# Single-column modulation matmuls, block-wise weight unpacking, and a later second half of the first norm in a fused AdaLN transformer block

## The diff under test

The scope is the start, the last units of the last pair, and the 4-bit weights.

- Modulation columns: a 512-feature vector was made as a row (4 products of one stationary column with 512 moving columns), copied out by ScalarE and turned into columns by TensorE. It is now made as columns directly: 16 products with a 128x128 block of wmod stationary and silu(c) as one moving column. The second gate goes from columns to rows through a diagonal matrix.
- In the last pair the three vectors are computed in units 13, 14 and 15 rather than all in unit 15, from three 1 MB loads rather than twelve of 256 KB.
- At the start: the second half of the first norm is moved behind three projections, the first projection begins per 128-feature block, the clamp of the first gate comes later, and the projection of q's second half stands ahead of the first scores.
- 4-bit weights: the features are taken in an interleaved order, so that the packed words are loaded for 64 rows twice, not 16 rows eight times for each of four blocks; the unpacking's first operation is now four of 128x128.
- In the last unit VectorE's and ScalarE's orders change; GpSimd's order does not.

```diff
 TensorE, start
-                    for k in range(KT):
-                        ins = pe.matmul(ps[0:1, 4 + j, :], silu_c[:, k:k + 1], wmod[:, j, k, :],
-                                        start=(k == 0), stop=(k == KT - 1))
-                    ins.then_inc(mod_row_done, 1)
...
+            def modulation_column(j, blocks, w, bank):
+
+                for f in range(KT):
+                    for k in range(KT):
+                        ins = pe.matmul(ps[:, bank, j * KT + f:j * KT + f + 1], blocks(w[:, j, k, :])[:, f, :],
+                                        silu_c[:, k:k + 1], start=(k == 0), stop=(k == KT - 1))
+                return ins
...
             transpose_rows(0)
-            pe.wait_ge(cols_ready, 1)
-            transpose_rows(1)
...
-            wait_h(0, 0)
             pe.wait_ge(ln_f_done, KT)
-            project(0, "q", A, 0, 0)
+            first_projection()
             project(0, "q", A, 1, 0)
             project(0, "q", A, 2, 0)
+            transpose_rows(1)
             modulation_rows()
             pe.wait_ge(ln_f_done, 2 * KT)
             project(0, "q", A, 3, 0)
             project(0, "k", A, 0, 0)
             bound_sum(0, Y_BANK)
+            wait_h(0, 1)
+            project(0, "q", A, 0, 1)
             pe.wait_ge(gate_row, 1)
             for g in range(G):
                 score(0, 0, g)
-            wait_h(0, 1)
-            project(0, "q", A, 0, 1)
 TensorE, last units
+                    if final and n == UNITS - 3:
+                        second_columns(0, 4, cols2_done)
+                    if final and n == UNITS - 2:
+                        second_columns(1, 3, cols2_done)
                     attend(it, n)
...
-                    second_modulation_rows()
+                    second_columns(2, 5, gate_col_done)
                     output_product(it, n - 1)
-                    second_modulation()
+                    gate_rows()
+
+                    pe.wait_ge(s_biased, PAIRS * HEADS)
                     second_transposes(0, (0, 1))
 VectorE, last unit
                     out_lo(it, n - 1)
+                    second_columns()
+                    gate_diagonal()
                     dequantise_gu(0, 0)
-                    dequantise_gu(0, 1)
                     add_product(it, n - 1, final)
-                    second_columns()
                     split_rows(1, 0, ln_f2)
                     split_rows(1, 1, ln_f2)
-                    dequantise_gu(1, 0)
+                    dequantise_gu(0, 1)
                     out_lo(it, n)
                     split_rows(1, 2, ln_f2)
                     split_rows(1, 3, ln_f2)
                     add_product(it, n, final)
+                    dequantise_gu(1, 0)
                     dequantise_gu(1, 1)
 ScalarE, last unit
-                hi_weights(0, 0)
-                hi_weights(0, 1)
...
                 second_norm(0)
                 second_norm(1)
+                hi_weights(0, 0)
...
+            hi_weights(0, 1)
             second_norm(2)
             second_norm(3)
             hi_weights(1, 0)
```

More of the change, by code:

```diff
@@ L174, in loads_in, with in_blocks @@
     return [r for r in range(NU + 4) if load_unit(r) == n]
+def in_blocks(ap):
+    return ap.rearrange("p (a f) -> p f a", f=KT)
 def width_of(c):
@@ L211, in build @@
     shifts = place("shifts", [P, 1 + PACK], I32)
+    gu_shifts = place("gu_shifts", [P, KT], I32)
     neg_half = place("neg_half", [P, NT], F32)
@@ L263, in build @@
     assert at[0] <= (nc.sbuf_usable_end() if callable(nc.sbuf_usable_end) else nc.sbuf_usable_end), at[0]
-    at[0] = base
+    at[0] = rows_at
     wmod = place("wmod", [P, 3, KT, H], F32)
@@ L273, in build @@
     g_tmp = place("g_tmp", [P, 2, H], F32)
-    mod_rows = place("mod_rows", [1, 2, H], F32)
     assert at[0] <= ring_at
     wmod2 = place("wmod2", [P, 3, KT, H], F32, h_at)
-    mod_rows2 = place("mod_rows2", [1, 3, H], F32, h_at + 3 * KT * H * 4)
+    gate_diag = place("gate_diag", [P, KT, P], F32, h_at + 3 * KT * H * 4)
     xn2 = [place(f"xn2_{t}", [P, H], F32, q_lo_at + t * S * 4 if t < NT // 2 else k_at + (t - NT // 2) * H * 4)
@@ L294, in build @@
     at[0] = ring_at
-    s4 = place("s4", [P, 2, 2, KT, P], F16)
-    z4 = place("z4", [P, 2, 2, KT, P], F16)
+    s4 = place("s4", [P, 2, 2, P], F16)
+    z4 = place("z4", [P, 2, 2, P], F16)
     nib = place("nib", [P, KT * P], I32)
@@ L302, in build @@
     at[0] = wo_raw_at
-    q4 = place("q4", [P, 2, 2, KT, P], I32)
+    q4 = place("q4", [P, 2, 2, P], I32)
+    at[0] = wo_raw_at + G * H * 4
     act2 = place("act2", [P, 2, HALF], F32)
@@ L397, in build @@
     z1_ready = sem("z1_ready")
+    shifts_ready = sem("shifts_ready")
     z1_stored = sem("z1_stored")
@@ L403, in build @@
     xn2_turned = sem("xn2_turned")
-    row2_done = sem("row2_done")
-    row2_moved = sem("row2_moved")
+    gate_col_done = sem("gate_col_done")
+    gate_diag_ready = sem("gate_diag_ready")
     cols2_done = sem("cols2_done")
@@ L530, in _, with load_wmod2 @@
                 turn(0, 0, g)
+            def load_wmod2(j, m):
+                sp.dma_start(wmod2[:, j, :, :], wm[:, m, :, :]).then_inc(mod_loaded[m], 16)
             def store_z1():
@@ L541, in load_gu @@
                 cols = bass.ds(c * P, width)
-                for k in range(KT):
[L543 to L548, removed]
-                             ).then_inc(gu_loaded[par], 16)
-                sp.dma_start(z4[:, par, m, :, 0:width],
-                             z_at[m][:, cols].unsqueeze(0).to_broadcast([P, KT, width])
+                sp.dma_start(q4[:, par, m, 0:width],
+                             qw[m][:, cols].unsqueeze(1).to_broadcast([H // PACK, PACK // KT, width])
+                             ).then_inc(gu_loaded[par], 16)
+                sp.dma_start(s4[:, par, m, 0:width],
+                             sc[m][:, cols].unsqueeze(1).to_broadcast([KT, P // KT, width])
+                             ).then_inc(gu_loaded[par], 16)
+                sp.dma_start(z4[:, par, m, 0:width],
+                             z_at[m][:, cols].unsqueeze(1).to_broadcast([KT, P // KT, width])
                              ).then_inc(gu_loaded[par], 16)
@@ L564, in unit @@
                         turn(it, nxt, g)
[L565 to L575, removed]
+                if final and n == NT + G - 1:
+                    sp.wait_ge(proj_done, PAIRS * NF)
+                    load_wmod2(0, 4)
+                    load_wmod2(1, 3)
+                if final and n == NT + G:
+                    sp.wait_ge(wo_ready, PAIRS * 2 * G + G)
+                    sp.wait_ge(z1_stored, 3 * 16)
+                    load_gu(0, 0)
+                    load_wmod2(2, 5)
+                if final and n == NT + G + 1:
+                    load_gu(0, 1)
                 if n == 1:
@@ L795, in _ @@
             nc.scalar.activation(c_tmp[:, 0, :], c_col[:, :], ACT.Exp, scale=-1.0).then_inc(silu_exp, 1)
-            def move_row(n, rows):
-                act.wait_ge(mod_row_done, n + 1)
-                nc.scalar.activation(rows[0:1, n % 2, :], ps[0:1, 4 + n % 2, :], ACT.Copy).then_inc(mod_row_moved, 1)
             def square_root(part, tiles):
@@ L805, in square_root, with first_norm @@
                                      ).then_inc(std_ready, 1)
-            def first_norm():
-                for k in range(2 * KT):
-                    half, f = k // KT, k % KT
+            def first_norm(half):
+                for k in range(half * KT, (half + 1) * KT):
+                    f = k % KT
                     if k == 0:
@@ L833, in _ @@
             act.dma_start(sdist[:, :], sqrt_dist).then_inc(consts_loaded, 16)
-            move_row(1, mod_rows)
             square_root(1, NORM_PARTS[1])
-            first_norm()
+            first_norm(0)
             def project_hi(it, kind, hd, n, half):
@@ L912, in many_keys @@
                         project_hi(it, *between)
-            for grp in EARLY_GROUPS[:5]:
+            for grp in EARLY_GROUPS[:3]:
+                project_hi(0, grp[0], A, grp[2], grp[3])
+            first_norm(1)
+            for grp in EARLY_GROUPS[3:5]:
                 project_hi(0, grp[0], A, grp[2], grp[3])
@@ L1116, in _ @@
             dve.sem_inc(cols_ready, 1)
[L1117 to L1138, removed]
             def next_consts(pair, hd):
@@ L1272, in many_keys @@
                     project_lo(it, *between)
-            bound_terms(0)
-            for grp in EARLY_GROUPS[:5]:
+            for k in range(KT):
+                split_rows(0, k, ln_f)
+            dve.wait_ge(consts_loaded, 32)
+            for hd in (A, B):
+                ins = dve.tensor_copy(consts[:, hd, :, :], table[:, 0, :, hd, :])
+            ins.then_inc(head_consts, 1)
+            normalise_rows(1)
+            for grp in EARLY_GROUPS[:3]:
+                project_lo(0, grp[0], A, grp[2], grp[3])
+            for j in range(2):
+                dve.scalar_tensor_tensor(out=h_tmp[:, j, :], in0=mod_cols[:, j, :], scalar=-1.0,
```

(122 more changed lines are left out.)

4 lines of the change are left out of this document (removed).

## The computation

```python
mod = (silu(c) @ wmod).reshape(6, 512)              # sa, ca, ga, sb, cb, gb
ga, gb = sign(ga) * max(|ga|, 0.25), sign(gb) * max(|gb|, 0.25)
h = layernorm(x) * (1 + ca) + sa
x = x + ga * attention(h, w_qkv, w_o)               # causal, bias -slope * sqrt(distance)
h = layernorm(x) * (1 + cb) + sb
Wg, Wu, Wd = dequant(4-bit q, scales, zeros)        # groups of 128 rows along K
x = x + gb * ((gate * sigmoid(gate) * up) @ Wd)     # gate = h @ Wg, up = h @ Wu
```

## The kernel as it stood

| what | before |
|---|---|
| time, median of 3 runs (lowest, highest) | 1102.57 us (1101.28, 1104.44) |
| the profiled execution's own time; its span | 1100.18 us; 1098.4 us |
| TensorE matmul busy | 1069.6 us (97%) |
| VectorE, ScalarE, GpSimd busy | 768.3, 576.0, 478.1 us |
| 0 to 60 us: TensorE busy | 5.65 + 9.20 + 5.23 + 10.00 + 6.66 + 9.99 us in its six tenths |
| granted clock in those tenths | 1.00, 1.00, 0.83, 1.00, 1.00, 0.83 |
| 60 to 80 us: TensorE busy; GpSimd busy | 20.00 us; 17.56 us |
| 80 to 860 us: TensorE busy | 777.39 of 780 us |
| 860 to 900 us, 900 to 920 us: TensorE busy, clock | 34.85 us, 0.96; 18.00 us, 0.83 |
| unpacking one 128x512 weight block on VectorE (three operations) | 0.49 + 0.69 + 0.69 us |
| its high part on ScalarE, its low part on GpSimd | 0.63 us, 1.27 us (up to 1.72) |
| residual add, statistics, their aggregate on VectorE | 0.69, 0.69, 0.18 us |
| the three-way product of one 128x512 bank (12 matmuls) at clock 1.0 | one matmul every 0.23 us |

### Its profile

How to read it: one execution, slowest core, us unless ns; L and a number is a source line. 1 busy time by engine, 2 the same in 40 slices (tenths; PEclk the granted TensorE clock), 3 DMA queues, 4 the chain that set the end, 5 groups by cost and what they waited for, 6 DMA issues and landing times.

```text
span 1098.4 us, 15592 instructions
## 1 busy us (share of the span) xinstructions
PE 1069.6 (97%) x5078; PEld 813.2 (74%) x5078; DVE 768.3 (70%) x1753; ACT 576.0 (52%) x1090; POOL 478.1 (44%) x452
## 2 busy tenths in 40 slices
PE   6899999999999999999999999999999989999998
PEld 3687777777887777778877776887777447888786
DVE  6578768784777588668767775777588746767545
ACT  3256657663766476556655664665476623333212
POOL 2372525452524365343435552525352445555321
PEclk9999999999999999999999999999999989999999
DMA  7246655874756476727573875466549852333131
GB/s 262 80 92 148 132 122 105 164 138 88 147 108 139 103 156 133 146 58 147 121 165 72 169 132 110 95 141 136 100 86 185 180 129 63 97 89 94 57 113 77
DMA packets 397153, 134.05 MB, mean 122 GB/s; under 512 B 332210, under 2 KB 386354, under 8 KB 397074
## 3 DMA queue, kind: packets, MB, share of 16 engines
q1 hardware_dynamic: 394914, 129.27, 55.2%
q10 hardware_dynamic: 2160, 3.79, 1.0%
HBM read 55.38 MB, written 2.13 MB: 52 GB/s over the span
## 4 chain that ended last, share of the span: by engine, by line
PE 88%; DVE 4%; DMA 2%; SPq 2%; POOL 1%; ACT 1%; issue 1%; ACTq 0%; DVEq 0%
PE ps L1434 17%; PE ps L1436 17%; PE ps L1435 17%; PE ps L1571 5%; PE ps L1572 5%; PE ps L1573 5%; PE ps L1584 5%; PE ps L1585 5%; PE ps L1586 5%; PE ps L1688 2%; PE ps L1689 2%; PE ps L1690 2%; DMA pt_even<-p 1%; SPq L507 1%; DVE p L1222 1%
## 5 line engine op out<-in xcount | busy, mean ns | idle before, releaser
L859 ACT ACTIVATE rows<-rows,low 128x128 f32<-128x128 f32 (+7 forms) x256 | 196.2, 767 | 99.0 <-DVE low L1201 98.6
L1201 DVE CUSTOM_DVE_ANT_0 rows<-ps,sdist,consts 128x128 f32<-128x128 f32 (+7 forms) x256 | 204.4, 815 | 57.3 <-PE ps L1436 54.4
L1222 DVE SCALAR_TENSOR_TENSOR p<-rows,inv_up,p 128x128 f16<-128x128 f32 (+5 forms) x192 | 178.3, 930 | 19.1 <-ACT p L876 16.7
L876 ACT ACTIVATE p<-rows,inv_up 128x128 f16<-128x128 f32 (+5 forms) x192 | 148.1, 771 | 55.3 <-DVE inv_up L1215 54.4
L690 POOL TENSOR_SCALAR rows<-rows,inv_up 128x128 f32<-128x128 f32 (+3 forms) x64 | 52.4, 818 | 275.8 <-DVE inv_up L1215 275.8
L1434 PE MATMUL ps<-k_hi,q_hi 128*128 128x512 f32 (+4 forms) x384 | 141.5, 369 | 4.0 <-DVE k_lo L1183 2.9
L1434 PE MATMUL ps<-h_hi,w_hi 128*128 128x512 f32 x320 | 129.7, 405 | 4.0 <-DVE h_lo L1091 4.0
L1436 PE MATMUL ps<-k_hi,q_lo 128*128 128x512 f32 (+4 forms) x384 | 131.4, 342 | 0.0
L1435 PE MATMUL ps<-k_lo,q_hi 128*128 128x512 f32 (+4 forms) x384 | 131.3, 342 | 0.0
L1435 PE MATMUL ps<-h_lo,w_hi 128*128 128x512 f32 x320 | 127.1, 397 | 0.0
L1436 PE MATMUL ps<-h_hi,w_lo 128*128 128x512 f32 x320 | 127.0, 397 | 0.0
(11 more groups left out here) (165 smaller groups left out, 2290.2 us busy)
## 6 DMA issues: line engine op xcount, KB each, us to landing
w_raw<-w_qkv_dram SPq DMA_DIRECT2D x72, 256.0 KB, 3.4
wo_raw<-w_o_dram SPq DMA_DIRECT2D x8, 1024.0 KB, 5.8
wmod<-w_mod_dram ACTq DMA_DIRECT2D x3, 1024.0 KB, 7.6
wmod<-w_mod_dram SPq DMA_DIRECT2D x12, 256.0 KB, 3.6
q<-gate_q_dram SPq DMA_DIRECT2D x40, 64.0 KB, 2.4
z<-z SPq DMA_DIRECT2D x20, 128.0 KB, 4.8
q<-up_q_dram SPq DMA_DIRECT2D x40, 64.0 KB, 3.7
qd<-down_q_dram SPq DMA_DIRECT2D x10, 256.0 KB, 3.4
```

The costliest lines, as they stand in the source:

```text
L859: nc.scalar.activation(e, e, ACT.Exp, scale=-1.0, bias=low[:, i % 2, g:g + 1], accum_out=rowsum[:, i % 2, g:g + 1]).then_inc(exp_done, 1)
L876: ins = nc.scalar.activation(pair_of(h, 0, w), row_of(h, w), ACT.Copy, scale=inv_up[:, i % 2, g:g + 1])
L1201: dve.tensor_tensor_reduce(out=halves(row_of(h, w), nb), in0=ps[:, bank:bank + nb, 0:wb], in1=halves(sdist[:, S - w:S], nb), scale=consts[ ...
L1222: dve.scalar_tensor_tensor(out=pair_of(h, w, 2 * w), in0=row_of(h, w), scalar=inv_up[:, i % 2, g:g + 1], in1=pair_of(h, 0, w), op0=ALU.mul ...
```

## Measured

The edit cost 1.2% of the run time.

| what | before | after |
|---|---|---|
| time, median (lowest, highest) | 1102.58 us (1101.28, 1104.44) | 1115.74 us (1114.87, 1116.87) |
| ratio, 95% interval | | 1.0117 (1.0105 to 1.0129) |
| profiled execution's time; span | 1100.18; 1098.4 us | 1116.57; 1114.8 us |
| TensorE matmul busy | 1069.6 us | 1081.8 us |
| VectorE, ScalarE, GpSimd busy | 768.3, 576.0, 478.1 us | 784.3, 573.2, 472.5 us |

The account below looks back on a forecast made before the run. TensorE was taken to bound the kernel, so only gaps and slow stretches at both ends could pay: 6 us saved at the start, 0 or 0.5 us lost at the end, likeliest 1097 us, range 1090 to 1103.

Parts of the forecast that it names:

- the columns themselves cost about the same as the rows: Modulation at the start and end: 32 loads a vector, an estimated 3.5 us, against 7.03 us for two vectors as rows.
- The estimate of 3.5 us for a vector: Modulation columns: 32 loads of a 128x128 float32 block per vector, one every 0.11 us.
- strongest way to the other side: Strided float32 weight loads cost twice, adding some 7 us, and the new GpSimd chain loses 4 more: 1108 us.
- The start saves 6 us: Start of the kernel: shorter waits and a faster clock, less transposes and what GpSimd takes back, sum to 6 us saved.
- The first projection was to end 5 us earlier: Start: VectorE normalises the second half later and the projection follows block by block, ending it some 5 us earlier.
- the 2.9 us wait for k_lo: Start: q's second half was to fill this TensorE wait.
- GpSimd, busy just behind, will take some back: Start: GpSimd, 17.56 of 20 us busy just behind, takes back some of the saving; no size given.
- Near 7 us of TensorE idle ahead of gate_up(0), with a slow clock behind: End: block 3's low part waits behind lo_weights(1, 0), whose unpacking waits for the last output product; near 7 us idle.
- It gives back the roughly 5 us won before it: End: the idle time ahead of gate_up(0) cancels roughly 5 us won earlier, leaving 0, or 0.5 us lost.
- The wait for o_lo: End: the 5.05 us wait shrinks to about 2, since one unpacking fewer stands ahead.
- the 2.0 us wait of unit 14: End: modulation columns fill this 2.0 us wait ahead of unit 14's attention.

## Looking back

### Why the prediction was wrong

The forecast was 1097 us and faster; it became 1115.74 us and slower, 13.2 us above the kernel before.

**The step that failed: "the columns themselves cost about the same as the rows".** It was the main cause. With the modulation made as rows again and all else left as changed, the kernel took 1103.99 us, a ratio of 0.9997 to the kernel before against 1.0117: the columns cost 13.2 us (give or take 2), as much as the whole change lost; its other losses, below, are balanced by what it gained. The estimate of 3.5 us for a vector came from two loads of an adjacent block at full clock, 0.11 us apart, and that price is right where it holds: the group with adjacent blocks took 3.63 us. Two things were missing in it.

- *The stride.* For two of the vectors the stationary blocks take every fourth float32 of a row, 16 bytes apart. Each load then took 0.237 us at a granted clock of 1.00, so that a vector took 7.40 us rather than 3.63, twice. With adjacent blocks alone the kernel took 1107.11 us: 9.0 us of the 13.2. The page "SBUF — State Buffer" of the Trainium skill, section "Door 1: The DMA port swizzle", says that SBUF has lines of 16 bytes and that an access which crosses to a new line pays; by it every element of a stride of four float32 pays. The trace agrees in direction, and gives the price here: 0.237 against 0.113 us. The prediction had named this as its strongest way to the other side (7 us, and another 4 from GpSimd, 1108 us), and it gave all slower outcomes together 0.10. The kernel showed the stride, and its price on the engine, 2 x (7.40 - 3.63) = 7.5 us, was that 7; the doubt should have been worth more than one chance in ten.
- *The clock.* TensorE went from 2.4 to 1.2 GHz while or after it made one-column products, busy all of the time. At the start the granted clock was 0.52 from 10 to 20 us, 64 passes (two for each float32 product) took 12.49 us (11.02 to 13.78 in the five profiles with columns at the start) where the rows had taken 7.03, and the first projection began at 27.62 us, against 22.64 with rows. In unit 13 the attention's matmuls behind the columns came every 0.43 us instead of 0.22. What shows it is a single execution of a kernel with adjacent blocks in the last units and 128 columns moved through each instead of one: 3.73 us for the same loads, and no fall in pace behind them in unit 13 or 14. It took 1102.76 us, some 3 us less than with adjacent blocks alone. The Trainium skill, page "TensorE: Matmul & The Clock Gate", section "What's actually happening", says that activity releases the throttle and that the clock is set by how busy TensorE has been; here the records call it busy for 10.00 of 10.00 us at 0.52, so the profile's busy share does not stand for what the clock follows.

These prices add up to more than 13.2 us: 9.0 for the stride and some 3 for the clock in the last units, and 5.2 up to the first unit's o_lo are 17.2. The kernel with rows gave some of its gain back, through the rows' copies and transposes and 3.12 us of waiting for o_lo in unit 12.

**"The start saves 6 us": wrong in sign.** It lost 6.9 us up to the first unit's o_lo. The first projection was to end 5 us earlier, but it began 1.0 us later, for the reason above; with rows in place of the columns it began 4.0 us earlier than in the kernel before, so the reordering itself did nearly what was forecast. The q half ahead of the scores did remove the 2.9 us wait for k_lo, but met 1.9 us of waiting for h_lo instead. "GpSimd, busy just behind, will take some back" was right and too vague: it waited 4.2 us for the gate's clamp, now late in VectorE's order, and gave TensorE 2.5 us of wait for w_lo. With the clamp alone put back the kernel took 1112.61 us, 4.5 us less. The row that told this was at hand: GpSimd's scaling of w_o at 58.64 us in the kernel before had no wait in front of it and stood ahead of w_lo.

**"Near 7 us of TensorE idle ahead of gate_up(0), with a slow clock behind": right.** It was 8.8 us ahead of the first product of the gate and up stage, and that product then ran at 0.43 us a matmul. With the orders of VectorE and ScalarE in that unit as before, the wait was 2.2 us and the kernel took 1107.14 us, 9.6 us less. The chain had been read off GpSimd's unchanged order. The size was short because VectorE's four 128x128 operations of the unpacking took 1.88 us rather than the 0.49 of the one before, and the block's low part and h's took 1.35 and 1.70 us rather than 1.3 each. The 1.88 us go with GpSimd at work beside them (a 128x512 operation of 1.29 us from 915.46); twice, at 898.38 and 918.77 us, when GpSimd had nothing to do as they began, the same four took 0.87 and 0.88. No run isolates this.

**"It gives back the roughly 5 us won before it": the 5 us were not won.** By the prediction's own terms the end loses 2 us, 5 won against 7 lost, and not 0 or 0.5. The wait for o_lo did shrink to 0.6 us in the last unit, and the 2.0 us wait of unit 14 was filled, but by columns of 7.4 us, so that units 13 and 14 lost 14.1 us (o_lo went from 5.2 to 19.3 us behind) before unit 15 won 10.6.

The parts do not add up to a neat sum. The three losses (columns, orders of the last unit, clamp) measured alone are 27.3 us; undone together they gave 18.7. Two waits of TensorE in that kernel account for a part: a new one of 4.1 us for the copy of the second gate's row, and 3.3 us for o_lo in unit 12 (1.7 in the change as made), behind the DMA transposes that follow the 1 MB loads. What is settled is that the rest of the change saves time: without the three parts it ran at 0.9947 of the kernel before, 1096.20 us. That this lies near the forecast of 1097 us is luck, since it is another kernel than the one forecast.

### What to carry to other kernels

Price a small matmul by its stationary load in the very access pattern that it will have, not by an adjacent one, and ask what the clock does behind a run of products with one moving column: here swapping the operands, or moving 128 columns for the same time, kept it. When one engine's order is changed and another's is not, read the unchanged order line by line for the item that now waits last, since all behind it waits as well. A wait filled with work is won only if the work is no longer than what it replaces.

### What the runs showed of the hardware

- One float32 pass with a stationary block of 128x128 took 0.113 us with adjacent elements and 0.237 us with a stride of 16 bytes, both at a granted clock of 1.00. (The 0.237 us are from 19 loads in 4.51 us.)
- 32 such passes with 128 moving columns took 3.73 us, with one column 3.63 us: the moving columns were nearly free.
- The pace of the matmuls behind one-column products halved and came back while TensorE worked on without a pause (slow from 863.4 to 867.0 us in the run with adjacent blocks).
- The records' granted clock is not always there: in the profile of that run it reads 1.00 from 10 to 30 us, though the 64 passes took 13.78 us, 0.215 us each, at adjacent blocks, and the first projection's matmuls behind them came every 0.43 us. The pace of like matmuls tells it better.
